# Two of four tiles, instead of one of four, summed by ScalarE in the shared rounds of a threshold search

**Trace summary.** How to read it: one execution, slowest core, us unless ns; L and a number is a source line. 1 busy time by engine, 2 the same in 40 slices (tenths; PEclk the granted TensorE clock), 3 DMA queues, 4 the chain that set the end, 5 groups by cost and what they waited for, 6 DMA issues and landing times.

```text
span 1335.9 us, 12176 instructions
## 1 busy us (share of the span) xinstructions
PE 880.0 (66%) x3816; PEld 544.1 (41%) x3816; DVE 971.6 (73%) x2098; ACT 636.1 (48%) x720; POOL 40.0 (3%) x57
## 2 busy tenths in 40 slices
PE   2669867947997699963215655578521655666798
PEld 0223356424343344441003535467200443555754
DVE  7789997155767667647979799892897979988520
ACT  3600011024766564625376777623638676852510
POOL 0000000001800000000000000000000000000000
PEclk9989988876999799986557867789755786768899
DMA  6865200056012130220000000000000000111511
GB/s 237 321 220 205 101 4 16 16 237 267 1 63 94 47 126 32 95 95 0 0 0 1 1 0 1 1 1 5 0 0 0 1 0 1 64 64 64 221 63 31
DMA packets 18830, 90.06 MB, mean 67 GB/s; under 512 B 2544, under 2 KB 7888, under 8 KB 8400
## 3 DMA queue, kind: packets, MB, share of 16 engines
q1 hardware_dynamic: 18768, 89.34, 17.7%
HBM read 71.51 MB, written 17.83 MB: 67 GB/s over the span
## 4 chain that ended last, share of the span: by engine, by line
DVE 38%; PE 29%; ACT 18%; issue 6%; DMA 4%; DVEq 4%; SPq 1%; ACTq 0%
ACT matrix_parts L556 5%; ACT matrix_parts L558 5%; PE ps L874 4%; PE ps L938 4%; DVE matrix_parts L1453 4%; PE ps L1055 4%; DVE matrix_parts L1359 3%; PE ps L681 3%; PE ps L928 3%; DVE s L1198 3%; DVE matrix_parts L1621 2%; ACT matrix_parts L538 2%; DMA arena<-in_adj 2%; DVE matrix_parts L1548 2%; DVE matrix_parts L1202 2%
## 5 line engine op out<-in xcount | busy, mean ns | idle before, releaser
L909 PE MATMUL ps<-s 64*128 64x512 f32 x256 | 99.3, 920 | 169.0 <-ACT matrix_parts L529 133.5
L909 PEld LDWEIGHTS ps<-s 64*128 64x128 f32 x256 | 33.4, 280 | 221.1 <-ACT matrix_parts L529 151.8
L556 ACT ACTIVATE matrix_parts<-matrix_parts 128x2048 f16<-128x2048 f32 x50 | 99.8, 1997 | 29.3 <-DVE matrix_parts L1412 18.5
L410 ACT ACTIVATE arena<-ps 128x512 f32<-128x512 f32 (+3 forms) x24 | 22.4, 954 | 190.4 <-PE ps L724 93.3
L1359 DVE TENSOR_REDUCE matrix_parts<-ps 128x1 f32<-128x2048 f32 x32 | 73.0, 2286 | 52.0 <-PE ps L909 51.8
L928 PE MATMUL ps<-ident,matrix_parts 128*128 128x128 f32 x416 | 69.0, 337 | 59.7 <-DVE matrix_parts L1621 23.9
L529 ACT ACTIVATE matrix_parts<-ps,matrix_parts 128x2048 f32<-128x2048 f32 x26 | 51.1, 1965 | 118.4 <-DVE matrix_parts L1359 118.1
L681 PE MATMUL ps<-matrix_parts,s 128*128 (+1 forms) x372 | 88.3, 396 | 20.3 <-DVE matrix_parts L1202 15.4
L558 ACT ACTIVATE matrix_parts<-matrix_parts 128x2048 f16<-128x2048 f32 x50 | 99.4, 1988 | 0.0
L938 PE MATMUL ps<-pb,matrix_parts 128*128 128x128 f32 x512 | 78.9, 327 | 24.1 <-ACT matrix_parts L538 24.1
L928 PEld LDWEIGHTS ps<-ident,matrix_parts 128*128 128x128 f32 x416 | 62.1, 177 | 75.1 <-issue 53.3
(11 more groups left out here) (316 smaller groups left out, 1728.9 us busy)
## 6 DMA issues: line engine op xcount, KB each, us to landing
arena<-in_adj SPq DMA_DIRECT2D x32, 1024.0 KB, 4.8
matrix_parts<-in_adjT SPq DMA_DIRECT2D x16, 1024.0 KB, 7.2
matrix_parts<-layer_weights SPq DMA_DIRECT2D x16, 1024.0 KB, 4.9
layer_weights<-arena SPq DMA_DIRECT2D x11, 1024.0 KB, 3.8
layer_weights<-zb SPq DMA_DIRECT2D x5, 1024.0 KB, 3.8
arena<-in_W SPq DMA_DIRECT2D x1, 1024.0 KB, 4.8
out<-zb SPq DMA_DIRECT2D x4, 256.0 KB, 2.8
pb<-in_W_inT SPq DMA_DIRECT2D x2, 128.0 KB, 5.0
```

Source lines behind the costliest of these rows:

```text
L556: nc.scalar.activation(unread_relu, e, ACT.Relu, scale=-1.0, bias=t, accum_out=act_relu[:, u:u + 1]).then_inc(sg("act_sums"), 1)
L909: mm = nc.tensor.matmul(ps[:, o:o + CH], qT[rows, (g * GRP + u) * P:(g * GRP + u + 1) * P], kT[rows, c * CH:(c + 1) * CH], start=True, sto ...
```

**Timings so far.**

| what | value |
|---|---|
| median of 3 runs | 1340.79 us (1338.09 to 1342.97) |
| profiled execution: its own time | 1338.39 us |
| profiled execution: its span | 1335.9 us |
| VectorE (DVE) busy | 971.6 us, 73% |
| TensorE (PE) matmul busy | 880.0 us, 66% |
| ScalarE (ACT) busy | 636.1 us, 48% |
| chain that ended last, by engine | DVE 38%, PE 29%, ACT 18% |
| `low_sum`, L1453, one | 2346 ns |
| Relu pass, L556, and Sign pass, L558, one each | 1997 ns and 1988 ns |

**Computes.**

```python
for n in range(STEPS):                       # 2 steps
    q = Xa @ W1.T @ W2.T
    k = Xa @ W3.T
    probs = softmax(q @ k.T)                 # 2048 x 2048
    sp, idx = sort(probs, descending)
    cs = cumsum(sp)
    mask[idx] = cs - sp < 0.9                # the kept entries
    A = probs * mask
    A = A / max(A.sum(-1), 1e-12)
    Xf = R @ Xf
    Xa = A @ Xa
    Z = Z + Xf @ U1[n].T + Xa @ U2[n].T
```

**Change tried.**

`SHARED = 2` is the number of tiles that VectorE sums in a shared round. Before, it summed three (`GRP - 1`) and ScalarE the fourth. Now ScalarE sums tiles 2 and 3, with a wait between them for its own counter, and the counts of ScalarE's sums are made to fit.

```diff
+SHARED = 2
...
         def sums_before(st, g):
 
-            group = [early_sums(i) + 2 * rounds(i) for i in range(NG)]
+            group = [early_sums(i) + 2 * (GRP - SHARED) * rounds(i) for i in range(NG)]
             return st * sum(group) + sum(group[:g]) + early_sums(g)
...
                 def evaluate(g, k):
 
                     act.wait_ge(sg("candidate"), (st * NG + g) * EVALS + k + 1)
-                    relu_and_sign(g, GRP - 1)
+                    before = sums_before(st, g) + 2 * (GRP - SHARED) * (k - EVALS + rounds(g))
+                    for u in range(SHARED, GRP):
+                        if u > SHARED:
+                            act.wait_ge(sg("act_sums"), before + 2 * (u - SHARED))
+                        relu_and_sign(g, u)
...
             def evaluate(st, g, i, next_max):
 
                 p = g % 2
-                for u in range(GRP - 1):
+                for u in range(SHARED):
                     low_sum(st, g, u)
                 if next_max is not None:
                     row_max(st, *next_max)
-                dve.wait_ge(sg("act_sums"), sums_before(st, g) + i * 2 + 2)
-                scalar_lows(p, range(GRP - 1, GRP))
+                dve.wait_ge(sg("act_sums"), sums_before(st, g) + (i + 1) * 2 * (GRP - SHARED))
+                scalar_lows(p, range(SHARED, GRP))
                 update(st, p, EVALS - rounds(g) + i)
```

**Estimate beforehand.** The prediction took whichever engine ends last in each shared round to bound the search. Its terms, -5 us (group 0), +15 us (groups 1 and 2) and +5 us (group 3), sum to +15 us: 1355.5 us, range 1348 to 1361 us.

**After the run.** Slower: a run takes 1.4% more time than it did.

The changed kernel took 1357.3 us (median of 4 runs, 1354.11 to 1359.72), the kernel before 1339.45 us in the same comparison (4 runs). The ratio is 1.0136, with a 95% interval of 1.0098 to 1.0174: the change makes the kernel slower by 1.4%, about 18 us. The profiled execution of after has a span of 1351.8 us, 15.9 us above that of before.

What follows compares the result with a forecast made beforehand.

Steps and rivals of the forecast that it cites:

- Group 0 gains 5 us: Group 0's four shared rounds: three gain about 0.9 us each, the fourth VectorE's whole 2.3 us; together -5 us.
- Groups 1 and 2 lose 4 and 3.5 us in each step: Shared rounds of groups 1 and 2: scaling, copy and last exponential move behind ScalarE's second tile; +15 us over two steps.
- Group 3 loses 4 us in step 0: Group 3, step 0: the scaling that starts TensorE and ScalarE's alternation up to the next step moves by 4 us.
- Group 3 in step 1 loses 1 us: Group 3, step 1: only VectorE's part, its later sums, lies on the chain; +1 us.
- The other side, 1318 us: ScalarE's idle time around the rounds absorbs the second tile, VectorE's 2.3 us counts in all ten; chance of faster 0.03.
- The price of a tile on ScalarE: Shared rounds: one tile's sums cost ScalarE 4.0 us; the change gives it 40 us in all.
- The 23 us forecast as VectorE's relief: Shared rounds: a tile costs VectorE 2.3 us, and the change takes 23 us of work from it.

**Why the prediction was right, and which term was too small.**

**The main cause.** ScalarE works its program in order, and in the shared rounds of groups 1 and 2 the second tile's sums (4.0 us) stand ahead of a scaling, a transposed copy and the last exponential of the next group, on which VectorE opens the next search. VectorE's openings of the next search in these four rounds come 20.2 us later in all than in the kernel before, while VectorE, relieved of 21 us of sums, stands idle (3.97 us in the first of them). The proof is the kernel before with nothing but a further, unread tile on ScalarE in these rounds: VectorE's work and its waits for sums unchanged, it took 1354.41 us against 1336.99 us (ratio 1.0134; the change has 1.0136), with 20.6 us at the four openings. That the two ratios are so close is in part chance: the change also gains 5.3 us in group 0 and loses 4.2 us in group 3.

The Trainium skill, "TensorE: Matmul & The Clock Gate", section "Architectural detail: the array is 16× 32×32, not 1× 128×128", says that ScalarE and VectorE are strict FIFO. The traces agree: in a variant of the change with the scaling put ahead of ScalarE's sums in groups 1 and 2, the scaling ran at 720.88 us without a wait; behind them, as in the change, it started at 729.18 us, when the second tile's Sign pass ended.

**Predicted: 1355.5 us, +15 us, with 1348 to 1361 as the range.** Measured: 1357.3 us, about +18 us. The direction and the range held, and the queue behind the second tile was the mechanism; what TensorE's clock adds to it was left out. The terms, one by one:

- *Group 0 gains 5 us, since both engines start at the candidate and VectorE's part was the longer.* Measured 5.3 us in the trace. With two tiles on ScalarE in group 0 alone the kernel took 1332.28 us, 4.7 us less than before.
- *Groups 1 and 2 lose 4 and 3.5 us in each step, 15 us in all, because everything behind the tile moves by the tile's length.* This term was too small: 20.2 us measured. The step left out was that the delay leaves TensorE idle for 4.64 us before the transposes instead of some 0.5 to 0.8 us, and that they then ran at 1.2 GHz, one set of the four in part only. The four sets of transposes took 9.2 us in sum before and 14.3 us after, and these 5.1 us lie in the chain behind the delayed scaling; without them the four openings lose 4.1, 3.8, 3.7 and 3.5 us, 15.1 us in all, as predicted. With 16 unread transposes put into that idle time the changed kernel took 1346.33 us (ratio 1.0083), the four sets took 8.3 us, and the openings lost 14.2 us.
- *Group 3 loses 4 us in step 0 on the alternation of TensorE and ScalarE.* The scaling came 4.1 us later than its round (12.3 us against 8.1 us in all), and 3.0 us were left at the first candidate of step 1 (2.4 us with the scaling put ahead and 2.5 us with the unread transposes, both with group 3 as in the change). Where group 3 was left as before, with two tiles in group 0 alone or with the unread tile, the same stretch was 1.6 and 1.8 us shorter than in the trace of the kernel before, so the change's own cost there is nearer 4.0 to 4.8 us.
- *Group 3 in step 1 loses 1 us, VectorE's wait.* Measured 1.3 us.
- *The other side, 1318 us, if ScalarE's idle time took in the second tile.* It did not: that idle time ends with the row maximum that the exponential ahead of the sums needs. What took most of the loss away was another order. With the scaling ahead of the two sums in groups 1 and 2 the kernel took 1338.69 us (ratio 1.0022), for TensorE then transposes under the sums, and the openings lose 6.6 us instead of 20.2 us.

That the measured time lies within 2 us of the predicted one is in part luck. The rounds that the change touches make some 19 us in the trace, 4 us more than predicted, and some 3 us were given back in stretches on which the change has no hold.

The price of a tile on ScalarE was read rightly from the trace: two passes of 1997 and 1988 ns. The 23 us forecast as VectorE's relief measured 21 us of busy time. In the forecast itself 1340.79 us and 15 us make 1355.8 us, where 1355.5 us was stated. The Trainium skill, "ScalarE: Activation LUTs", section "What ACT_TABLE_LOAD costs", has about 1990 ns for one pass over 2048 columns with a bias for each partition; the trace agrees.

Single stretches on which the change has no hold (up to the search, between its rounds, behind it) differ from trace to trace by up to 4 us; the cause of that is not shown. The profiled execution of after is the fastest of the four (1354.11 us), so its 15.9 us lie below the median's 18 us.

**What to carry to other kernels.**

When work is moved to an engine that is idle half of the time, look at what stands behind the new work in that engine's program, not at its busy share: here 4 us on ScalarE delayed a chain of four operations on three engines, and the relief of VectorE turned into waiting. Where a round has nothing behind it, the same move is a gain, so it can be made in those rounds alone; elsewhere, first put ahead the short operation that sets another engine to work, which here took most of the loss away but left no gain (ratio 1.0022, against 0.9964 for group 0 alone). And when a delay leaves TensorE idle, read the granted clock of the work behind it: here the lower clock added 5.1 us to a loss of 15.1 us.

**What the runs showed of the hardware.**

Sixteen transposes of 128x128 took 1.94 us at a granted clock of 1.00 and 3.65 us at 0.50. In the eight places of two traces with 4.6 to 5.0 us of idle time ahead of them (the change, and the unread tile) they took 3.35 to 3.65 us; in the eight with 0.5 to 0.9 us (the kernel before, and two tiles in group 0 alone) 1.94 to 2.73 us. With 2.08 us of unread transposes put into the same wait, and 2.63 us idle behind them, they took 1.94 us again, at 1.00.

The idle time ahead is not the whole story. In the change's round of group 1, step 0, the clock fell in the wait itself (0.99 over 725.10 to 728.40 us, 0.50 over 728.60 to 729.60 us). In that of group 2 it was 0.50 already under the eight matmuls ahead of the wait and stayed there, while under the same eight in the kernel before it rose (0.50 over 798.30 to 801.30 us, 1.00 from 801.50 us); why it did not rise in the change is not shown.

The Trainium skill, "TensorE: Matmul & The Clock Gate", section "What's actually happening", tells of the same two levels, 1.2 and 2.4 GHz, with the lower one as the state of an idle array that activity lifts. The traces agree on the levels, on the fall in a wait and on the rise in the kernel before; the eight matmuls of the change are a case in which work did not lift it.
